# Attention block: queries and keys projected with the weight standing, split per channel, and laid out for the heads through DRAM

**Profiler page.** The page is one execution under the profiler, slowest core; times in us unless marked ns, Lnnn a source line. Parts: engine busy times, 40 slices in busy tenths (PEclk is TensorE's granted clock), DMA queues, the critical chain, the costliest instruction groups (busy, mean ns, idle before and its releaser), DMA issues. The chain is left out here.

```text
span 673.4 us, 12750 instructions
## 1 busy us (share of the span) xinstructions
PE 547.2 (81%) x4116; PEld 419.3 (62%) x4116; DVE 457.0 (68%) x1110; ACT 375.1 (56%) x713; POOL 338.1 (50%) x342
## 2 busy tenths in 40 slices
PE   0466899899898988888988999895999999999500
PEld 0355554565555544552477888784998999999400
DVE  2786984699929894677379586461898665666257
ACT  1155389438780778407774533552887666666304
POOL 3447055115430355004443577782577888877615
PEclk9977899989997999889999999997999999999855
DMA  8996000000000000000030263356899888887593
GB/s 293 309 308 243 1 3 2 1 3 1 2 1 1 3 1 2 2 1 4 1 131 1 98 221 140 133 174 195 231 246 220 138 141 149 145 134 116 63 366 131
DMA packets 57582, 73.36 MB, mean 109 GB/s; under 512 B 5104, under 2 KB 50864, under 8 KB 57520
## 3 DMA queue, kind: packets, MB, share of 16 engines
q1 hardware_dynamic: 40960, 51.15, 24.3%
q0 software_dynamic: 14448, 19.31, 16.5%
q10 hardware_dynamic: 2112, 2.10, 0.9%
HBM read 33.22 MB, written 39.12 MB: 107 GB/s over the span
## 5 line engine op out<-in xcount | busy, mean ns | idle before, releaser
L1219 POOL DMA_INDIRECT acc_dram<-yout,xin x79 | 125.3, 1587 | 50.0 <-ACT yout L1347 19.2
L634 DVE TENSOR_REDUCE nmax<-a_ps 128x2 f32<-128x768 f32 (+3 forms) x88 | 95.6, 1121 | 15.3 <-PE a_ps L782 15.0
L443 POOL TENSOR_SCALAR_AFFINE_SELECT probs<-probs 128x256 f32<-128x256 f32 (+1 forms) x96 | 48.5, 515 | 94.7 <-ACT probs L509 94.7
L509 ACT ACTIVATE probs<-a_ps 128x1024 f32<-128x1024 f32 (+1 forms) x96 | 81.3, 886 | 13.7 <-PE a_ps L804 12.4
L780 PE MATMUL a_ps<-KTt,QT 96*128 96x128 bf16 (+3 forms) x256 | 69.0, 341 | 18.5 <-DVE nmax L634 10.3
L1207 POOL DMA_INDIRECT xs_dram<-xrow,idx x64 | 67.0, 1047 | 29.6 <-issue 18.0
L1861 PE MATMUL gate_ps<-w_all,rxT_hi 128*128 x316 | 78.2, 330 | 2.4 <-DVE rxT_lo L1673 1.3
L410 POOL TENSOR_TENSOR rot<-rot,rest 128x512 f32<-128x512 f32 x16 | 21.9, 1371 | 86.2 <-DVE rest L606 86.2
L1667 DVE TENSOR_TENSOR h<-rsilu,gate_ps 128x176 f32<-128x176 f32 x79 | 26.6, 336 | 47.1 <-ACT rsilu L1326 46.8
L780 PEld LDWEIGHTS a_ps<-KTt,QT 96*128 96x128 bf16 x256 | 26.7, 105 | 49.7 <-DVE nmax L634 27.5
L1884 PE MATMUL y_ps<-w_all,hT_hi 128*128 x237 | 57.2, 310 | 0.5 <-DVE hT_lo L1678 0.4
(11 more groups left out here) (265 smaller groups left out, 1488.9 us busy)
## 6 DMA issues: line engine op xcount, KB each, us to landing
xs_dram<-zeros SPq DMA_DIRECT2D x1, 10783.5 KB, 37.8
xin<-xs_dram SPq DMA_DIRECT2D x79, 136.5 KB, 2.9
w_all<-in_wex_dram SPq DMA_DIRECT2D x16, 480.0 KB, 4.0
acc_dram<-zeros SPq DMA_DIRECT2D x2, 2176.0 KB, 16.3
x_all<-in_x_dram SPq DMA_DIRECT2D x4, 512.0 KB, 6.7
acc_dram<-yst SPq DMA_DIRECT2D x4, 512.0 KB, 3.0
raw<-in_wex_dram SPq DMA_DIRECT2D x16, 128.0 KB, 5.2
total<-acc_dram SPq DMA_DIRECT2D x4, 512.0 KB, 10.0
```

Of the source, the lines that this page charges most:

```text
L443: pool.affine_select(out=pr, in_=pr, pattern=[[0, nh], [1, P]], compare_op=ALU.is_ge, fill=0.0, base=0, channel_multiplier=-1).then_inc(ma ...
L509: nc.scalar.activation(dst, src, ACT.Exp, scale=float(DH) ** -0.5).then_inc(a_act, 1)
L634: nc.vector.tensor_reduce(nmax[:, i, h:h + nh].rearrange("p (b h) -> p b h", h=hb), src, AX.X, ALU.max, negate=True).then_inc(a_dve, 1)
L1219: pool.indirect_dma_start(out=acc[a][:, :], out_offset=bass.IndirectOffsetOnAxis(ap=xin[:, p % XIN, XROW - 1:XROW].bitcast(mybir.dt.uint32 ...
```

**Old kernel.**

- median of 3 executions: 678.09 us (676.89 to 679.64)
- the profiled execution: 675.62 us, its span 673.4 us
- busy in the span: TensorE, VectorE, ScalarE, GpSimd: 547.2, 457.0, 375.1, 338.1 us
- first matmul of the first `max`: 62.23 us
- first matmul behind attention (line 1732): 339.46 us
- first transfer of maxima to `QT` (line 364): 77.95 us

**Task.**

```python
q, k, v = (proj(Wq), proj(Wk), proj(Wv))         # each (B, 16, 512, 16)
q = _apply_rope(q, cos, sin)                     # pairs of channels (even, odd) are rotated
k = _apply_rope(k, cos, sin)
scores = einsum('bhqd,bhkd->bhqk', q, k) / math.sqrt(dh)
scores = jnp.where(causal, scores, jnp.finfo(jnp.float32).min)
probs = softmax(scores)
attn = einsum('bhqk,bhkd->bhqd', probs, v)
...
x = x + _layernorm(_L0_attn_ref(_layernorm(x), Wq, Wk, Wv, Wo))
x = x + _layernorm(_L0_ffn_ref(_layernorm(x), ...))
```

**Patch.** The projection weights' columns of queries and keys are reordered: all even channels of the heads, then all odd ones, channel by channel and head by head. A block of 128 weight columns now stands in TensorE and the 512 tokens of a batch stream (`blk`, four to a batch: even and odd queries, even and odd keys), so that the result has channels in partitions and tokens along the row, and the rotation is arithmetic between whole blocks. Each block is split into its high, middle and low part (`parts`, two buffers), and each part exists once. A `put` writes the three parts of a block to a DRAM buffer; a `get` reads each of the six slots of `QT` or `KTt` back from it, in rows of the head layout. Both are issued by SyncE on the queue that also carries the zeros and the maxima. The transposes of the stacks and the copies behind them are gone. The transposed input `xT` holds a whole batch, since a block needs all four tiles of tokens. The causal mask is added by one matmul to each bank of PSUM and no longer by one to each head. A ring's slot at a segment's start waits for its own last user of the segment before and no longer for all of them. All four item lists are new; the one of the opening segment is shown.

```diff
-P_USERS = {"turn": "AD", "qk": "D", "v": "A", "stack": "A"}
+P_USERS = {"turn": "AD", "blk": "D", "v": "A"}
...
 P_ORDER = [
+    ("xn", 0), ("xn", 1), ("xn", 2), ("turn", 0), ("xn", 3), ("turn", 1), ("turn", 2), ("rot", 0), ("turn", 3),
+    ("put", 0), ("v", 0), ("blk", 0), ("blk", 1), ("high", 0), ("rot", 1), ("split", 0), ("split", 1), ("rot", 2),
+    ("high", 1), ("put", 1), ("rot", 3), ("get", 0), ("blk", 2), ("blk", 3), ("v", 1), ("v", 2), ("put", 2),
+    ("split", 2), ("put", 3), ("high", 2), ("high", 3), ("split", 3), ("get", 1), ("v", 3),
 ]
...
-        xT_hi = sb("xT_hi", [P, 2, KT, P], F32R)
-        xT_lo = sb("xT_lo", [P, 2, KT, P], F32R)
-        rot = sb("rot", [P, 2, 2 * D])
-        rest = sb("rest", [P, 2, 2 * D])
-        stack = sb("stack", [P, 2, 2 * H, SR], BF16)
+        xT_hi = sb("xT_hi", [P, KT, S], F32R)
+        xT_lo = sb("xT_lo", [P, KT, S], F32R)
+        rot = sb("rot", [P, 2, S])
+        rest = sb("rest", [P, 2, S])
+        parts = sb("parts", [P, 2, 3, S], BF16)
...
-            dst = (QT if c < 2 else KTt)[0:SR, p % 2, (c % 2) * OCT:(c % 2 + 1) * OCT, s * P:(s + 1) * P]
-            copy(dst, p16[0:SR, unit(seg, item), :].rearrange("p (h n) -> p h n", h=OCT)).then_inc(sem_used, 1)
...
+                elif kind == "put":
+                    c = item[1]
+                    sp.wait_ge(low_ready, p * 4 + c + 1)
+                    if p >= 2:
+                        sp.wait_ge(qk_in[c // 2], 16 * SLOTS * (p - 1))
+                    sp.dma_start(t["qk"][p % 2, c // 2, :, c % 2].rearrange("m p n -> p m n"), parts[:, c % 2]
+                                 ).then_inc(put_in[c % 2], 16)
+                elif kind == "get":
+                    c = item[1]
+                    for i in range(2):
+                        sp.wait_ge(put_in[i], 16 * (2 * p + c + 1))
+                    if p >= 2:
+                        sp.wait_ge(a_ready, seg.start["a"])
+                    for s, part in enumerate(SLOTS_OF[c]):
+                        sp.dma_start((KTt if c else QT)[s * DH:(s + 1) * DH, p % 2].rearrange("p h n -> p (h n)"),
+                                     t["qk"][p % 2, c, part].rearrange("b (i h) n -> (b i) (h n)", h=H)
+                                     ).then_inc(qk_in[c], 16)
...
-                    s = item[1]
-                    pool.wait_ge(p_dve, seg.at("pD", ("qk", s)))
-                    pool.tensor_tensor(rot[:, s % 2, :], rot[:, s % 2, :], rest[:, s % 2, :],
-                                       ALU.add).then_inc(roped, 1)
-                    if a is None and s == TB - 1:
+                    c = item[1]
+                    pool.wait_ge(p_dve, seg.at("pD", ("blk", c | 1)))
+                    to = rot[:, c % 2]
+                    pool.tensor_tensor(to, to, rest[:, c % 2], ALU.add if c % 2 else ALU.subtract).then_inc(roped, 1)
+                    if a is None and c == 3:
                         scales(1)
                 elif kind == "split":
-                    s = item[1]
-                    pool.wait_ge(mid_ready, 2 * (p * TB + s + 1))
-                    r, sk = heads(rest[:, s % 2, :]), slots(stack[:, s % 2])
-                    for h, low in ((0, Q_LOW), (H, K_LOW)):
-                        pool.tensor_tensor(sk[:, h:h + H, low, :], r[:, h:h + H, :], sk[:, h:h + H, SLOT_MID, :],
-                                           ALU.subtract).then_inc(low_ready, 1)
+                    c = item[1]
+                    pool.wait_ge(mid_ready, p * 4 + c + 1)
+                    pool.tensor_tensor(parts[:, c % 2, 2], rest[:, c % 2], parts[:, c % 2, 1],
+                                       ALU.subtract).then_inc(low_ready, 1)
...
-                    act.wait_ge(roped, p * TB + s + 1)
-                    if s >= 2:
-                        wait_unit(act, seg, ("stack", s - 2, 3))
-                    r, sk = heads(rot[:, s % 2, :]), slots(stack[:, s % 2])
-                    for h, where in ((0, Q_HI), (H, K_HI)):
-                        src = r[:, h:h + H, :].unsqueeze(2).to_broadcast([P, H, 3, DH])
-                        nc.scalar.copy(sk[:, h:h + H, where, :], src).then_inc(high_ready, 1)
-                    if a is None and s == TB - 1:
+                    c = item[1]
+                    n = p * 4 + c
+                    act.wait_ge(roped, n + 1)
+                    if n >= 2:
+                        act.wait_ge(put_in[c % 2], 16 * (n // 2))
+                    nc.scalar.copy(parts[:, c % 2, 0], rot[:, c % 2]).then_inc(high_ready, 1)
...
-                elif kind == "qk":
-                    s = item[1]
+                    cols = slice(s * P, (s + 1) * P)
+                    nc.vector.tensor_tensor(xT_lo[:, :, cols], p_ps[:, unit(seg, item), 0:KT * P].rearrange(
+                        "p (k n) -> p k n", k=KT), xT_hi[:, :, cols].bitcast(F32), ALU.subtract).then_inc(p_dve, 1)
+                elif kind == "blk":
+                    c = item[1]
+                    n = p * 4 + c
                     wait_unit(dve, seg, item)
-                    if s >= 2:
-                        dve.wait_ge(rest_ready, p * TB + s - 1)
-                        dve.wait_ge(low_ready, 2 * (p * TB + s - 1))
-                        dve.wait_ge(mid_ready, 2 * (p * TB + s - 1))
+                    if c % 2 == 0 and n:
+                        dve.wait_ge(low_ready, n)
                     ps = p_ps[:, unit(seg, item), :]
-                    sin = pairs(rope[:, s, 1, :])
-                    nc.vector.tensor_tensor(heads(rot[:, s % 2, :]), heads(ps),
-                                            rope[:, s, 0, :].unsqueeze(1).to_broadcast([P, 2 * H, DH]), ALU.mult)
-                    sd = pairs(rest[:, s % 2, :])
-                    for e in range(2):
-                        ins = nc.vector.tensor_tensor(sd[:, :, :, e], pairs(ps)[:, :, :, 1 - e],
-                                                      sin[:, :, :, e].to_broadcast([P, 2 * H, DH // 2]), ALU.mult)
-                    ins.then_inc(p_dve, 1)
+                    nc.vector.tensor_tensor(rot[:, c % 2], ps, rope[:, 0], ALU.mult)
+                    nc.vector.tensor_tensor(rest[:, 1 - c % 2], ps, rope[:, 1], ALU.mult).then_inc(p_dve, 1)
                 elif kind == "split":
-                    s = item[1]
-                    dve.wait_ge(high_ready, 2 * (p * TB + s + 1))
-                    r, sk = heads(rest[:, s % 2, :]), slots(stack[:, s % 2])
-                    nc.vector.tensor_tensor(r, heads(rot[:, s % 2, :]), sk[:, :, SLOT_HI, :],
+                    c = item[1]
+                    n = p * 4 + c
+                    dve.wait_ge(high_ready, n + 1)
+                    nc.vector.tensor_tensor(rest[:, c % 2], rot[:, c % 2], parts[:, c % 2, 0],
                                             ALU.subtract).then_inc(rest_ready, 1)
-                    dve.wait_ge(rest_ready, p * TB + s + 1)
-                    for h, where in ((0, Q_MID), (H, K_MID)):
-                        src = r[:, h:h + H, :].unsqueeze(2).to_broadcast([P, H, 2, DH])
-                        nc.vector.tensor_copy(sk[:, h:h + H, where, :], src).then_inc(mid_ready, 1)
-                    if a is None and s == 1:
+                    dve.wait_ge(rest_ready, n + 1)
+                    nc.vector.tensor_copy(parts[:, c % 2, 1], rest[:, c % 2]).then_inc(mid_ready, 1)
...
+                elif kind == "blk":
+                    c = item[1]
+                    pe.wait_ge(p_act, seg.at("pA", ("turn", TB - 1)))
+                    pe.wait_ge(p_dve, seg.at("pD", ("turn", TB - 1)))
+                    if a is None:
+                        pe.wait_ge(w_lo, 1)
+                    r = take(seg, item)
+                    cols = slice(c * P, (c + 1) * P)
+                    for k in range(KT):
+                        ins = products(nc, p_ps[:, r, :], (wqkv_hi[:, k, cols], wqkv_lo[:, k, cols]),
+                                       (xT_hi[:, k, :], xT_lo[:, k, :]), k == 0, k == KT - 1)
+                    ins.then_inc(p_ready, 1)
+                elif kind == "v":
                     s = item[1]
                     pe.wait_ge(p_act, seg.at("pA", ("turn", s)))
                     pe.wait_ge(p_dve, seg.at("pD", ("turn", s)))
-                    if a is None and s == 0:
+                    if a is None:
                         pe.wait_ge(w_lo, 1)
                     r = take(seg, item)
-                    cols = slice(0, 2 * D) if kind == "qk" else slice(2 * D, 3 * D)
+                    rows = slice(s * P, (s + 1) * P)
                     for k in range(KT):
-                        ins = products(nc, p_ps[:, r, 0:cols.stop - cols.start],
-                                       (xT_hi[:, s % 2, k, :], xT_lo[:, s % 2, k, :]),
-                                       (wqkv_hi[:, k, cols], wqkv_lo[:, k, cols]), k == 0, k == KT - 1)
-                    ins.then_inc(p_ready, 1)
-                elif kind == "stack":
-                    s, c = item[1:]
```

(114 more changed lines are left out.)

52 lines of the change are left out of this document (14 added, 38 removed).

**Effect.** The edit cost 13.2% of the run time.

The changed kernel took 766.6 us (median of ten executions, 760.57 to 770.8) against 676.89 us of the kernel before (median of ten as well): 1.132 times as long, 95% interval 1.128 to 1.135. It is 90 us slower where 15 us less was forecast. The profiled execution took 769.19 us, its span is 767.5 us.

What follows compares the result with a forecast made beforehand. TensorE was taken as the limit in attention: its four segments fall from 277 to 242 us, the opening loses 20 us, net 15 us of 678. Forecast 663 us, range 646 to 682; faster 0.74, same 0.09, slower 0.17.

Steps and rivals of the forecast that it cites:

- the four attention segments 242 us: Attention's four segments: predicted to fall from 277 us to 242 us, through 31 us of transposes and some 4 us of gaps.
- The gets run on idle transfer engines and end inside the segment: Later batches' reads back from DRAM: claimed to run on idle transfer engines and finish inside the attention segment.
- The forecast's own way to the other side: Three segment starts: late gets, some 6 us each, and maxima waiting for VectorE eat the gain, 684 us; slower 0.17.
- The first put lands at 65 us behind the zeros, the first maximum comes at 82: Opening: first put lands behind the zeros at about 65 us; first maximum at 82 us, 20 us later than before.
- 20 were forecast: Opening batch: predicted to lose 20 us, its first maximum moving from 62.2 to 82 us.
- The four segments lose 35 us: Attention's four segments: lose 31 us of transposes beside attention work and some 4 us of TensorE's gaps, from 277 us.
- 31 us of transposes that run beside attention: Attention: three quarters of the removed transposes, about 31 us, run where TensorE is the limit, so their removal counts.
- 4 us of gaps: Attention's four segments: TensorE's remaining gaps were predicted to shrink along with its work, by some 4 us.

**Why the prediction was wrong.**

The main cause of the measured 766.6 us is the way back from DRAM. The changed kernel writes queries and keys to DRAM (a put for each of four blocks) and reads them back in the layout of the heads. Reading the queries and keys of one batch back takes two groups of six transfers (two gets), and a group wrote 16 adjacent partitions at a time at 131 GB/s, 12 us. The maxima of every batch stood behind them for 17.8 to 21.3 us with TensorE idle. With the same bytes spread over 96 partitions the rate was 208 to 229 GB/s and the kernel took 724.2 us. With the zeros also moved out of the opening it took 702.65 us, and with the gets of the last two batches cut to a sixteenth as well 684.03 us, against 677.7 us of the kernel before, measured beside it.

Set against the forecast of 663 us: it gave the four attention segments 242 us, and they took 336. Of these 94 us, 58 are the waits at three segment starts, and some 30 are a gain that was not there even with nearly all waits taken away; some 6 more came with the waits beyond their own length, as told below of the clock. The opening lost 14.5 us more than forecast.

The Trainium skill, "SBUF — State Buffer", section "Door 1: The DMA port swizzle", says that a transfer's bandwidth depends on how many of the 16 SBUF ports its partitions reach, and gives 104 GB/s for a transfer of 1 MiB to partitions 0 to 15. The trace agrees in the direction and is higher, 131 GB/s for six such blocks in a row; no row here shows the ports themselves.

**"The gets run on idle transfer engines and end inside the segment": the step that failed.** The engines were idle, but the gets were never priced. In front of batches 2 and 3 the keys' get also needed the last put, and that put stood behind the queries' gets in the one queue: for batch 2 it was issued at 247.18 us and landed by 261.21, where a put's median is 2.7 us. With the gets cut to a sixteenth of their bytes, in the same order, it landed in 2.8 us and the wait was gone. So two gets of 12 us and a put came one after the other, from 243.9 to 276.0 us, and TensorE had run out of work at 255.2 us. (These 32 us are some 5 more than the two gets and a put's median add up to; no row splits them.) In front of batch 1 no put stood between: both gets were issued from 157.2 us on, and the maxima began at 185.9, 17.8 us after TensorE had run out of work. At the three segment starts this cost 17.8, 20.8 and 19.8 us, 58 us in all. The forecast's own way to the other side named late gets at these starts, at 6 us each: the right mechanism at a third of its size. Nor did the forecast ask when a get could be issued: the list put the queries' gets behind the first put of the keys, an estimated 7 to 8 us later than their own data for batch 2. What an earlier place would save was not run.

The Trainium skill, "DMA: Bandwidth & Descriptors", section "Queues, rings and completion order", says that each DMA engine consumes the descriptors of a ring in order, though a later one may finish its write before an earlier one. The trace agrees in the order, by the put that landed 14 us after its issue behind six gets; no row shows the rings.

**"The first put lands at 65 us behind the zeros, the first maximum comes at 82": the zeros were right, the gets behind them were too cheap.** The zeros are written to DRAM on the same queue at the start. The first put landed at 64.5 us, where 65 was forecast, as the wait of ScalarE in the changed kernel shows:

```profile
64.46 0.62 ACT L466 CAST parts<-rot 128x512 bf16<-128x512 f32 x1 [14.05 <-DMA qk_dram<-parts]
```

But from there to the first maximum it took 32 us and not 17, since the queries' get at 131 GB/s again held up the puts of the keys (issued by 70.2 us, landed by 81.9), and the keys' own get came behind them. The opening lost 34.5 us where 20 were forecast. With the rows spread the first maximum came at 87.7 us, and with the zeros moved away as well at 68.3 us, so that the zeros cost 19.4 us there.

**"The four segments lose 35 us": right in the two full segments alone, and there 13 us.** The forecast took the 31 us of transposes that run beside attention, and 4 us of gaps, off the time one for one. With the rows spread, the zeros late and the gets of the last two batches cut short, the two full segments took 68.7 and 68.6 us instead of 75.2: 13 us together. TensorE's busy time fell by about 8 us in each. The first attention segment, which also sheds transposes, did not get shorter but took 71.2 us instead of 65.3 without its wait, and the last one, which never had any, took 63.3 us instead of 61.6. So the four together took 277.0 us, 5.1 of them that wait, where the kernel before took 277.3. The forecast had nothing for a segment that starts behind an idle TensorE, nor for the new orders.

**The clock, which the forecast left out.** In the changed kernel TensorE had been idle for 20 us when the last batch's maxima began, and its granted clock was at the 1.2 GHz level (0.50). Over this segment, which makes no queries or keys, a lower mean clock goes with a longer time, each read from one profiled execution. In the changed kernel it took 66.8 us at 0.81, and with nothing changed but the bytes of the gets, which takes the wait before it away, 65.0 at 0.84. With the rows spread it took 67.3 at 0.78; with the zeros late as well 66.8 at 0.80, and with the wait taken away there too 63.3 at 0.92. The kernel before took 61.6 at 0.92. So on these readings a wait cost some 2 to 3.5 us beyond its own length, and the clock is not at 1.00 without one either. The busy times at the start of this segment in the changed kernel:

```profile
366.00:371.00 5.00, 4.86 (x24) 2.89 (x25) 2.66 (x3) 0.00 (x0) 0.00 (x0) 0.50 0.02 3
371.00:376.00 5.00, 3.71 (x21) 1.72 (x20) 4.55 (x6) 0.00 (x0) 0.00 (x0) 0.84 0.00 0
376.00:381.00 5.00, 4.57 (x21) 2.15 (x20) 4.63 (x4) 0.00 (x0) 0.00 (x0) 0.50 0.00 0
381.00:386.00 5.00, 5.00 (x28) 4.84 (x27) 1.88 (x5) 0.00 (x0) 0.00 (x0) 0.60 0.00 0
```

The first two columns behind the length are TensorE's matmuls and weight loads, the third VectorE; 0.50, 0.84, 0.50 and 0.60 are the clock.

**What stays open.** The 6 us that the first attention segment loses without its wait, with nearly all new waits taken away, are split by no run between its low clock (0.79 against 0.97) and its new order. The rows tell this much: TensorE is busy 59.6 us instead of 58.9 there, and apart from the wait at the end it is idle 11.6 us instead of 6.4. Most of these 5 us are two waits for GpSimd, which zeroes what the causal mask hides in the probabilities; in the kernel before, TensorE has no such wait in this segment (line of the waits: total us, times, longest):

```profile
PE att_ps L814 <- POOL probs L447: 4.1, 2, 3.5
```

Just ahead of the longer one GpSimd sets a constant tile for 6.9 us (91.4 to 98.3), which in the kernel before it did in the opening, at 56.4 us. So the new order explains these 4 us as a reading, and the low clock would be why the busy time did not fall; neither was tried. Nor were the new mask matmuls or the new orders run alone.

**What to carry to other kernels.**

Price a transfer by a row of the same shape (partitions written, bytes per partition), measured first if there is none, and not by the rate that another transfer of the kernel reached: here 131 GB/s against about 300 for the zeros made each get 12 us. Then lay the chain of put, get and first use out in time beside the moment at which the compute engine runs out of other work; idle transfer engines are no proof that a transfer is hidden. If the destination rows may be permuted, try spreading one transfer over far-apart partitions: here it gave 42 us. And look for a short transfer, on which the next step hangs, behind a long one in the same queue: here it took 14 us instead of 2.7. Putting it in front was not run here.

**What the runs showed that was not expected.**

A step of six partitions between the rows of a transfer, with the same bytes, sources and row length, raised the rate from 131 GB/s to between 208 and 229 and took 42 us off the kernel; the forecast had no term for where a transfer lands. And work taken from TensorE did not shorten the segment in which the clock fell: with nearly all waits gone, TensorE in the first attention segment had 381 matmuls instead of 537 and was still busy 59.6 us instead of 58.9, at a mean granted clock of 0.79 instead of 0.97. In the two full segments, at 0.95 to 0.98, the busy time fell by some 8 us each.
